# A residual product moved from the second quarter of a batch into the first, and the tail's down product split by token tile

**Profile.** How to read it: one execution, slowest core, us unless ns; L and a number is a source line. 1 busy time by engine, 2 the same in 40 slices (tenths; PEclk the granted TensorE clock), 3 DMA queues, 4 the chain that set the end, 5 groups by cost and what they waited for, 6 DMA issues and landing times. The chain is left out here.

```text
span 664.3 us, 14576 instructions
## 1 busy us (share of the span) xinstructions
PE 568.0 (85%) x5028; PEld 322.9 (49%) x5028; DVE 448.2 (67%) x1310; ACT 345.6 (52%) x759; POOL 240.9 (36%) x299
## 2 busy tenths in 40 slices
PE   1789977997899989989899899989998875999993
PEld 1356644353444554544554544544543442566662
DVE  6276863677868878878878878878884251455552
ACT  4332842654665675575675665665665510344441
POOL 6563216312204334334334334334331312255553
PEclk9996979959989999999999999989998988899998
DMA  6800000014033034043042034024010516333330
GB/s 170 296 2 8 1 1 0 1 62 73 2 88 48 2 104 64 2 124 43 2 130 37 1 108 59 3 97 71 1 34 3 159 37 141 84 98 103 100 92 12
DMA packets 36553, 40.91 MB, mean 62 GB/s; under 512 B 5900, under 2 KB 29801, under 8 KB 36482
## 3 DMA queue, kind: packets, MB, share of 16 engines
q1 hardware_dynamic: 32434, 32.74, 20.5%
q0 software_dynamic: 3040, 6.32, 2.9%
q10 hardware_dynamic: 1008, 0.92, 0.6%
HBM read 24.27 MB, written 16.41 MB: 61 GB/s over the span
## 5 line engine op out<-in xcount | busy, mean ns | idle before, releaser
L857 ACT ACTIVATE stage<-bank 128x512 f32<-128x512 f32 x320 | 182.3, 597 | 110.4 <-PE bank L1458 110.3
L1458 PE MATMUL bank<-k,q 48*128 48x128 bf16 (+3 forms) x512 | 125.9, 313 | 17.8 <-ACT stage L857 9.1
L1458 PE MATMUL bank<-q,k 50*128 50x384 bf16 (+3 forms) x512 | 123.8, 312 | 0.0
L1179 DVE TENSOR_REDUCE blocks<-bank 128x4 f32<-128x512 f32 x128 | 84.9, 684 | 31.7 <-PE bank L1458 30.6
L1174 DVE TENSOR_REDUCE rowmax<-bank 128x1 f32<-128x512 f32 x128 | 84.1, 683 | 24.5 <-PE bank L1458 24.3
L1782 PE MATMUL bank<-stage,vv 128*32 128x512 f32 (+3 forms) x1024 | 92.1, 456 | 0.0
L1458 PEld LDWEIGHTS bank<-k,q 48*128 48x128 bf16 x512 | 36.7, 95 | 91.7 <-DVE blocks L1179 35.1
L1458 PE MATMUL bank<-causal,pick 64*128 64x128 bf16 (+1 forms) x320 | 74.8, 235 | 0.0
L1458 PE MATMUL bank<-causal,identb 64*128 64x256 bf16 (+2 forms) x320 | 74.8, 235 | 0.0
L1458 PE MATMUL bank<-causal_t,pick 64*128 64x128 bf16 (+1 forms) x320 | 73.5, 233 | 0.0
L1458 PE MATMUL bank<-causal_t,identb 64*128 64x256 bf16 (+2 forms) x320 | 73.4, 233 | 0.0
(11 more groups left out here) (261 smaller groups left out, 1200.3 us busy)
## 6 DMA issues: line engine op xcount, KB each, us to landing
stage<-expert_rows SPq DMA_DIRECT2D x47, 128.5 KB, 2.1
q<-q_parts SPq DMA_DIRECT2D x14, 384.0 KB, 6.4
gate_up<-in_gate_up SPq DMA_DIRECT2D x1, 4096.0 KB, 13.7
q_parts<-qt SPq DMA_DIRECT2D x7, 384.0 KB
k<-k_parts SPq DMA_DIRECT2D x14, 192.0 KB, 6.8
xres<-in_x SPq DMA_DIRECT2D x8, 256.0 KB, 3.7
q_parts<-qt SPq DMA_DIRECT2D x7, 256.0 KB
expert_rows<-pad_rows SPq DMA_DIRECT2D x10, 128.5 KB
```

The costliest lines, as they stand in the source:

```text
L857: a.activation(w_ring[u][:], bank[score_bank(b, kv, u)][:], ACT.Exp).then_inc(s["exp_done"], 1)
L1179: v.tensor_reduce(four, filled[:].rearrange("p (n c) -> p n c", n=TILES), AX, ALU.max).then_inc(s["max_done"], 1)
L1458: mm = lambda o, l, r, start=True, stop=True: t.matmul(o, l, r, start=start, stop=stop)
```

**Starting point.**

| | before |
|---|---|
| median of three runs | 668.88 us |
| profiled execution, its own time | 666.15 us |
| span of that execution | 664.3 us |
| busy: TensorE / VectorE / ScalarE / GpSimd | 85% / 67% / 52% / 36% |
| mean granted clock of TensorE | 0.944 |

**Computes.**

```python
x = x + splat_attention(layernorm(x))

# second layer: gamma is one maximum over all batches
xn = (x - mu) * rsqrt(var + 1e-3) * ln_gamma + ln_beta
w_q = clip(round(weight / (beta + EPS)), -1, 1)
xq = clip(xn * 128 / gamma, -128 + EPS, 128 - EPS)       # "clip"
x = x + (xq @ w_q) * (gamma * beta / 128)                # "Y"

# third layer: 16 query heads, 4 key heads, head size 8, causal
q, k, v = rope(xn @ Wqa @ Wqb), rope(k of xn @ Wkva @ Wkvb), v of the same
x = x + softmax(q k^T / sqrt(8), causal) v @ Wout + bout

# fourth layer: 16 experts, each token goes to one, plus a shared part
shared = (silu(xn @ w_gate.T) * (xn @ w_up.T)) @ w_down.T   # "DOWN"
x = x + shared + expert_out
```

**Patch.** Y goes from step 3 of quarter 1 to step 6 of quarter 0, so VectorE's addition and statistics of it and GpSimd's normalisation go along (they are placed relative to it). The clip that feeds Y goes from step 6 to step 2 of quarter 0 on VectorE. In the tail the down product of each token tile goes to a bank of its own, VectorE adds each tile by itself, between the operations of the slot table, and each scatter waits for its own tile. The products that keep TensorE busy before the slots go from 24 to 28.

```diff
@@ PLAN
  (0, 5): [('AVT', -1)],
+ (0, 6): [('Y', 2)],
  (0, 8): [('OT', -1)],
  (0, 9): [('OUTP', -1)],
- (1, 3): [('Y', 2)],
  (1, 5): [('CT', 0)],
  (1, 7): [('T3', -1)],
@@
-AV_COPY_AT, CLIP_AT, VALUES_AT = 3, (0, 6), (0, 4)
+AV_COPY_AT, CLIP_AT, VALUES_AT = 3, (0, 2), (0, 4)
@@
-WARM_NORM, WARM_SLOT = 16, 24
+WARM_NORM, WARM_SLOT = 16, 28
@@
+        DOWNB = [POSTB, AVB, PREB, bank[1]]
@@ GpSimd, down_scatter
+                if b == B - 1:
+                    pool.wait_ge(s["last_rows"], j + 1)
+                elif j == 0:
+                    pool.wait_ge(s["post_free"], bank_uses("DOWN", b))
                 if j == 0:
-                    pool.wait_ge(s["post_free"], bank_uses("DOWN", b))
                     pool.wait_ge(s["expert_in"], b + 1)
@@ VectorE, tail
             v.tensor_tensor_scan(ends[:], ones[:, 0:NE], ntile[:], 0.0, ALU.mult, ALU.add).then_inc(s["table"], 1)
-            carry(B - 1, 1, tail_use("DOWN"))
+
+            def last_carry(j):
+                dve.wait_ge(s["last_down"], j + 1)
+                v.scalar_tensor_tensor(rows[1][:, j, P:2 * P], DOWNB[j][:, 0:P], 0.5, xres[:, B - 1, j],
+                                       ALU.mult, ALU.add).then_inc(s["last_rows"], 1)
+
+            last_carry(0)
             dve.wait_ge(s["table"], 6)
             v.tensor_scalar(ended[:], ends[:], slot_no[:, 0:1], None, ALU.is_le).then_inc(s["table"], 1)
+            last_carry(1)
...
+            last_carry(2)
...
+            last_carry(3)
             dve.wait_ge(s["table"], 13)
@@ TensorE, tail
                     pe.wait_ge(s["last_hid"], 2)
-                    down_products()
+                    for j in range(TILES):
+                        for c in two:
+                            last = mm(DOWNB[j][:, 0:P], hid[:, c, P * j:P * j + P], down_t[:, c], c == 0, c == 1)
+                        last.then_inc(s["last_down"], 1)
@@
             keep_warm(WARM_SLOT)
-            pe.wait_ge(s["post_free"], tail_use("DOWN") + 1)
+            pe.wait_ge(s["last_rows"], TILES)
```

More of the change, by code:

```diff
@@ L395, in build @@
             route score_tanh expert_in tanh_g place_ready numbered
-            rows_sent0 rows_sent1 pads_sent pad_ready table table_ps table_ready last_inner last_sg last_hid
+            rows_sent0 rows_sent1 pads_sent pad_ready table table_ps table_ready last_inner last_sg last_hid last_down last_rows
             slot_in0 slot_in1 slot_in2 slot_in3 slot_in4 slot_in5 slot_in6 slot_in7 d_xt_ps d_xt_ready d_gu_ps d_tanh d_sg d_hid d_ht_ps d_ht_ready d_dn_ps
```

**Predicted.** TensorE was taken to set the pace in the attention batches and to lose time to waits. 668.9 us, plus 4 for the later T3, minus 1.8 in the tail, gave 671 us, range 660.5 to 679.

**Effect.** Slower: a run takes 2.5% more time than it did.

| | before | after |
|---|---|---|
| median | 665.18 us (10 runs, 659.58 to 669.86) | 681.30 us (10 runs, 678.23 to 683.03) |
| ratio, 95% interval | | 1.0248, 1.0214 to 1.0281 |
| span of the profiled execution | 664.3 us | 679.3 us |
| busy: TensorE / VectorE | 568.0 / 448.2 us | 577.7 / 450.5 us |
| mean granted clock | 0.944 | 0.923 |

The kernel became slower, by 16.1 us in the medians. The direction had been forecast, the size had not: 671 us, 2 us over the time known then, with a range to 679. The three runs known then put the time before at 668.88 us, ten runs put it at 665.18. One median further down (late statistics with idle products) covers two groups of runs, five from 664.0 to 666.6 us and five from 673.2 to 675.2; the ratio beside it leaves out the four slowest, and its profile is of the first group.

A forecast was written before the change was run, and what follows sets the result against it.

The forecast's parts named there:

- The wait for the addition of Y disappears and is taken back at T3: Quarter 1, TensorE: CT's wait for Y's addition, about 0.8 us a batch, goes and is lost again at transpose T3.
- xn3 about 0.8 us later: Chain from output product to T3: about 2.3 us of new VectorE work against a 0.82 us gap delays xn3 about 0.8 us.
- The wait at T3 grows: Step 7 of quarter 1: TensorE reaches T3 sooner, waits longer; T3 starts about 0.8 us later in six batches.
- The price of a wait is its length: TensorE in the attention batches: the delay at T3 counted as about 0.8 us per batch, about +4 us in all.
- The tail gains 1.8 us, all on the path: Tail: with additions by tiles the scatters begin about 1.8 us earlier, all of it on the path.
- the 0.8 us that batch 0 was to gain: Body 0 has no T3, so it keeps the 0.8 us of CT's wait as a gain.

The follow-up runs named there:

- late statistics with idle products: Changed kernel with Y's statistics and normalisation back at their old steps and idle products in TensorE's waits: 669.93 us, 1.0034 times the kernel before.

**Why the prediction had the direction and not the size.**

The main cause: moving the product Y and its VectorE work ahead of the output product made TensorE idle in the second quarter of six batches, both by delaying the work that it waits for there and by taking away a product that had filled the wait, and the idle time brought TensorE's granted clock down to its lower level for several microseconds in each. With Y and its clip put back and the tail's split left in, the kernel took 666.15 us, 1.0025 times the kernel before (0.9992 to 1.0059). With the changed kernel's waits filled by idle products it took 670.42 us instead of 681.30 (1.0084 and 1.0248 times the kernel before): 10.9 us of the loss go with the clock. In the traces, the stretch of a batch from the head average (VectorE's AVT) of quarter 0 to that of quarter 2 went from 26.7 to 30.4 us in the mean. Of these 3.6 us, 1.7 go with the clock (28.7 with idle products), 1.5 more go when Y's statistics and normalisation also stay at their old steps (27.2, in one traced execution of that kernel), and 0.4 stay.

- **The wait for the addition of Y disappears and is taken back at T3.** Right. TensorE's transpose of the next shifts no longer waited for that addition (5.5 us before), and the wait of the transpose T3 for xn3, the rows that GpSimd normalises, rose from 2.8 to 8.7 us in six batches.
- **xn3 about 0.8 us later.** The step was mis-sized: T3 came 13.48 us after the head average of quarter 0 instead of 11.57, 1.91 us later (batch 2). The prediction set about 2.3 us of new VectorE work against gaps and left 0.8. In fact the addition of the output product came 1.26 us later, and behind it the cast of the shifts took 0.86 us instead of 0.17, because GpSimd's normalisation of Y had moved beside it. With that normalisation alone put back the cast took at most 0.18 us and T3 came 12.84 us after the head average in batch 2, but the time stayed at 679.34 us. With idle products holding the clock at its full level, the six stretches were 11.5 us longer than before the change, where six times 0.8 us had been forecast, 4.8.
- **The wait at T3 grows.** Right, but it was not the only one. The row maxima are also VectorE's work and share its delay, and the prediction left them out; TensorE waited 13.3 us for them where it had been 1.0 before.
- **The price of a wait is its length.** This is the step that failed. The prediction counted 0.8 us per batch for waiting and put the clock at nothing, without a reason. The clock took 10.4 us of the six stretches: they summed to 182.3 us, and to 171.9 with idle products in the waits. In batch 2, TensorE had idle times of 0.91, 0.20 and 0.82 us one after another, with work between them; in the last of them the granted clock fell to 0.50, the 1.2 GHz level, and it stayed there from about 254.5 to 261.3 us, through a further wait of 1.10 us at T3. The 141 matmuls from T3 on took 16.68 us instead of 15.17, and 15.17 again with idle products in the waits. The Trainium skill (TensorE: Matmul & The Clock Gate, "A second HAM failure mode: psum-queue depth-cycling") tells of a kernel whose short idle times between groups of matmuls make the clock swing between its two levels. This trace agrees: no single wait in the second quarter of the six batches was longer than 1.62 us, and the clock fell to 0.50 in each of them.
- **Fewer statistics in the way would repair it.** This was no step of the prediction but a theory formed from the trace behind it, and it was wrong too. With Y's statistics and normalisation back at their old steps the kernel still took 678.74 us. T3 was then only 0.43 us later than before the change (batch 3 against batch 2 of before), but TensorE was idle for 2.55 us between the head average and T3 instead of 1.63: the chain from the output product over its addition, statistics and GpSimd's normalisation to T3 kept its length (9.76 us, before 9.77), and the 1.16 us of Y's product no longer stood inside it.
- **The tail gains 1.8 us, all on the path.** Half right. The first scatter came 1.74 us earlier after the down products began, but the first slot was loaded only 0.29 us earlier. The padding rows go to the same buffer, and their stores, issued one by one, became the last thing that the slots wait for (landing at 574.6 us, load at 575.4). With the tail's split alone the time was 666.15 us against 665.77 of the kernel before, no gain that the runs resolve.

What stays open: in the two traces the rest of the program was 6.9 us shorter after the change, which hides part of the 21.9 us lost in six stretches. With idle products it was the same: the stretches were 11.5 us longer, the median only 4.7 us above that of the kernel before. VectorE's head average of batch 0 stood anywhere from 164.3 to 173.9 us in the traces of seven kernels, so differences ahead of it, and with them the 0.8 us that batch 0 was to gain, are not put down to the change.

**What to carry to other kernels.**

A piece of TensorE's work that stands inside a chain of other engines can be worth more there than its own length: moved out of the chain, it leaves a hole, and here the work behind the hole ran at half the clock for several microseconds. So a move is costed by the idle time that it opens and by the granted clock behind that, read in windows of one batch, not by the length of the waits in the list alone. And before the last producer of a buffer is sped up, look for the second last, here the padding stores, which left 0.29 us of 1.74.

**What the hardware showed that was not expected.**

- The granted clock fell to 0.50 after several short idle times, none over 1.62 us, with TensorE at work between them: in batch 2 during the third of 0.91, 0.20 and 0.82 us, in batch 3 during a wait of 1.62 us at T3 that followed the same three, in batch 1 only at about 206.7 us, 1.9 us after such a wait had ended. In the same place of the kernel before, idle times of 0.86 and 0.46 us (1.63 us in all between the head average and T3, in batch 2) left it at 1.00, and it was 1.00 there in all six batches.
- A cast of 128x16 elements on VectorE took 0.82 to 0.87 us in all six batches while GpSimd ran a 128x512 addition, and 0.17 us at the same place of a batch before the change; it ended with the GpSimd operation. The Trainium skill (SBUF — State Buffer, "Who interferes with whom") says that VectorE and GpSimd share a pair of ports, that a cast can take it, and that the later of the two waits until the first has finished. This trace agrees: in batch 2 the GpSimd addition ran from 250.00 us for 1.03, the cast from 250.20 for 0.86, so both ended within 0.03 us.
